# Triangular inverses without the trip through DRAM: one-hot products on TensorE, substitution on GpSimd, turns on VectorE

## The diff under test

The blocks no longer leave the chip. GpSimd picks each partition's own 16x16 block out of AT (`own_blocks`); TensorE multiplies it by 15 one-hot matrices (`spread_rows`), so that row r of a block stands in all 16 partitions of the block; ScalarE copies these rows out of PSUM in two parts (`copy_rows`); GpSimd substitutes on 128 partitions, with one column of the inverse in each (`invert`). VectorE turns the result into T16 in 32x32 squares (`turn_inverse`), and T is from there on made by VectorE transposes of U, not by products on TensorE. The loops of x32 and merge32 alternate over two groups of rows.

```diff
+    row_at, row_end = {}, [0, 0]
+    for n, some in enumerate(((0, 1, 2, 3, BASE - 3, BASE - 2), range(4, BASE - 3))):
+        for r in some:
+            row_at[r] = (n, row_end[n])
+            row_end[n] += HB * (BASE - 1 - r)
...
-            def blocks_out(f):
-                sp.wait_ge(at_done, f.it + 1)
-                for q in range(NQ):
-                    rows = slice(q * Q, (q + 1) * Q)
-                    sp.dma_start(a_dram[q].rearrange("h s t -> s h t"), AT[f.par][rows, :, rows]).then_inc(blk_out, 16)
-                sp.wait_ge(blk_out, 16 * NQ * (f.it + 1))
-                if f.it >= 1:
-                    sp.wait_ge(inv_step, INV * f.it)
-                for i in range(2):
-                    half = slice(i * BASE, (i + 1) * BASE)
-                    sp.dma_start(blk[i * NQ * HB:(i + 1) * NQ * HB], a_dram[:, :, half, half].rearrange("q h s t -> (q h) s t")).then_inc(blk_in, 16)
...
-                sp.wait_ge(inv_step, INV * (f.it + 1))
...
-                sp.dma_start(t_dram.rearrange("q h t j -> (q h) (t j)"),
-                             inv[0:NQ * HB, 0].rearrange("p t j -> p (t j)")).then_inc(inv_out, 16)
-                for i in range(2):
-                    half = slice(i * BASE, (i + 1) * BASE)
-                    sp.dma_start(u_dram[:, :, half, half].rearrange("q h j t -> (q h) j t"),
-                                 inv[i * NQ * HB:(i + 1) * NQ * HB, 1]).then_inc(inv_out, 16)
...
-                for q in range(NQ):
-                    sp.dma_start(T16[f.par][q * Q:q * Q + BASE], t_dram[q].rearrange("h t j -> t h j")).then_inc(t_in, 16)
-                for q in range(NQ):
-                    rows = slice(q * Q, (q + 1) * Q)
-                    sp.dma_start(U[f.par][rows, :, rows], u_dram[q].rearrange("h j t -> j h t")).then_inc(u_in, 16)
...
-            for cleared in (T64, T16[0], T16[1], U[0], U[1]):
+            for cleared in (T64, U[0], U[1]):
                 pool.memset(cleared[:], 0.0).then_inc(zeroed, 1)
-            pool.memset(eye[:], 0.0).then_inc(eye_done, 1)
-            pool.wait_ge(eye_done, 1)
-            pool.affine_select(out=eye[:], in_=eye[:], compare_op=ALU.not_equal, fill=1.0, base=0,
-                               pattern=[[-1, BASE], [1, BASE]], channel_multiplier=0).then_inc(eye_done, 1)
-            pool.wait_ge(eye_done, 2)
-            pool.wait_ge(ones_done, 1)
-            def unit(like, n):
-                return ones[0:n, 0:1].rearrange("p (a t) -> p a t", a=1).to_broadcast(like)
+            pool.tensor_tensor(eye[:], eye16[:], L16[:, 0, BASE:Q], ALU.add).then_inc(eye_done, 1)
+            for a in range(NBLK):
+                pool.tensor_copy(pick[:, :, a, :], ident[:, a * BASE:a * BASE + BASE - 1].rearrange("p (r n) -> p r n", n=1)
+                                 .to_broadcast([P, BASE - 1, BASE])).then_inc(picks, 1)
+            pool.wait_ge(low_set, 1)
+            pool.tensor_scalar(half_of[:, 0, :], low[:, 0:1].to_broadcast([P, BASE]), 1.0, None, ALU.add).then_inc(eye_done, 1)
+            pool.tensor_scalar(half_of[:, 1, :], low[:, 0:1].to_broadcast([P, BASE]), -1.0, None, ALU.mult).then_inc(eye_done, 1)
+            pool.wait_ge(eye_done, 3)
...
+            def own_blocks(f):
+                pool.wait_ge(at_done, f.it + 1)
+                if f.it >= 1:
+                    pool.wait_ge(blk_done, f.it)
+                if f.it >= 2:
+                    pool.wait_ge(wo_scaled, f.it - 1)
+                for q in range(NQ):
+                    rows = slice(q * Q, (q + 1) * Q)
+                    last = pool.tensor_tensor(own[rows].rearrange("p h n t -> p h (n t)"), AT[f.par][rows, :, rows],
+                                              half_of[rows].rearrange("p (a n) t -> p a (n t)", a=1).to_broadcast([Q, HB, Q]), ALU.mult)
+                    last.then_inc(own_done, 1)
+                pool.wait_ge(own_done, NQ * (f.it + 1))
+                if f.it >= 1:
+                    pool.wait_ge(rows_done, 2 * f.it)
+                pool.tensor_tensor(blk[:], own[:, :, 0, :], own[:, :, 1, :], ALU.add).then_inc(blk_done, 1)
...
+                pool.tensor_copy(inv[:], eye[:].rearrange("p (a t) -> p a t", a=1).to_broadcast([P, HB, BASE])).then_inc(inv_open, 1)
+                pool.wait_ge(inv_open, f.it + 1)
+                for r in range(BASE - 1):
+                    n, lo = BASE - 1 - r, sum(row_end[0:row_at[r][0]]) + row_at[r][1]
+                    pr = prod[:, 0:HB * n].rearrange("p (h t) -> p h t", t=n)
+                    pool.wait_ge(rows_copied, 2 * f.it + row_at[r][0] + 1)
+                    if r > 0:
+                        pool.wait_ge(inv_step, at + 2 * r)
+                    pool.tensor_tensor(pr, rowb[:, lo:lo + HB * n].rearrange("p (h t) -> p h t", t=n),
+                                       inv[:, :, r:r + 1].to_broadcast([P, HB, n]), ALU.mult).then_inc(inv_step, 1)
+                    pool.wait_ge(inv_step, at + 2 * r + 1)
+                    pool.tensor_tensor(inv[:, :, r + 1:BASE], inv[:, :, r + 1:BASE], pr, ALU.subtract).then_inc(inv_step, 1)
+                pool.wait_ge(inv_step, at + INV)
...
+                pool.tensor_tensor(V[:], inv[:].rearrange("p h (a t) -> p h a t", a=1).to_broadcast([P, HB, 2, BASE]),
+                                   half_of[:].rearrange("p (a n) t -> p a n t", a=1).to_broadcast([P, HB, 2, BASE]), ALU.mult).then_inc(v_done, 1)
+                pool.wait_ge(v_done, f.it + 1)
+                pool.wait_ge(zeroed, 3)
+                if f.it >= 2:
+                    pool.wait_ge(solved, 2 * (f.it - 1))
+                for q in range(NQ):
+                    rows = slice(q * Q, (q + 1) * Q)
+                    pool.tensor_copy(U[f.par][rows, :, q * Q:q * Q + BASE], V[rows, :, 0, :]).then_inc(ul_set, 1)
...
             def one(f, b, c, a):
+                if f is not None:
+                    own_blocks(f)
                 if a is not None:
                     spread_beta(a)
-                if b is not None:
-                    scale_w_out(b)
                 if f is not None:
                     invert(f)
+                if b is not None:
+                    scale_w_out(b)
...
+                pe.wait_ge(rows_copied, 2 * f.it + 2)
...
+            def spread_rows(f, n):
+                pe.wait_ge(blk_done, f.it + 1)
+                pe.wait_ge(picks, NBLK)
+                if n == 1:
+                    pe.wait_ge(rows_copied, 2 * f.it + 1)
+                for r in range(BASE - 1):
+                    of, at = row_at[r]
+                    if of == n:
+                        last = nc.tensor.matmul(bank[2][:, at:at + HB * (BASE - 1 - r)], pick[:, r].rearrange("p a n -> p (a n)"), blk[:, :, r + 1:BASE], start=True, stop=True)
+                last.then_inc(rows_done, 1)
...
-            def merge16_t(f, b):
-                pe.wait_ge(xm_done, 3 * b.it + 1)
+            def merge16(b):
+                pe.wait_ge(xm_done, XM * b.it + 1)
                 pe.wait_ge(halves, 2 * NQ)
-                pe.wait_ge(u_in, 16 * NQ * (b.it + 1))
-                if f is not None:
-                    pe.wait_ge(qsq_done, f.it + 1)
-                else:
-                    pe.wait_ge(wt_copied, 5)
-                for i in range(HB):
-                    for q in range(NQ - 1):
-                        rows = slice(q * Q, (q + 1) * Q)
-                        last = nc.tensor.matmul(bank[6][rows, i * Q:(i + 1) * Q], U[b.par][rows, i, rows], L16[rows, i, :],
-                                                start=True, stop=True)
-                last.then_inc(t_done, 1)
...
             def x32(b):
                 pe.wait_ge(t0_set, b.it + 1)
-                for q in (0, 2):
-                    rows, low = slice(q * Q, (q + 1) * Q), slice((q + 1) * Q, (q + 2) * Q)
-                    for i in range(HB):
+                for i in range(HB):
+                    for q in (0, 2):
+                        rows, low = slice(q * Q, (q + 1) * Q), slice((q + 1) * Q, (q + 2) * Q)
                         last = nc.tensor.matmul(bank[5][low, i * Q:(i + 1) * Q], AT[b.par][rows, i, low], T64[rows, i, 0:Q],
...
-                low = slice(Q, 2 * Q)
+                pe.wait_ge(xm_done, XM * b.it + 2)
                 for i in range(HB):
-                    last = nc.tensor.matmul(bank[7][low, i * Q:(i + 1) * Q], U[b.par][low, i, low], X32[low, i, :],
-                                            start=True, stop=True)
-                last.then_inc(t_done, 1)
-                for q in (0, 2):
-                    rows, low = slice(q * Q, (q + 1) * Q), slice((q + 1) * Q, (q + 2) * Q)
-                    for i in range(HB):
+                    for q in (0, 2):
+                        rows, low = slice(q * Q, (q + 1) * Q), slice((q + 1) * Q, (q + 2) * Q)
...
-                        pe.wait_ge(*((t0_set, b.it + 1), (u0_set, b.it + 1))[n])
+                        if n == 1:
+                            pe.wait_ge(u0_set, b.it + 1)
```

(123 more changed lines are left out.)

37 lines of the change are left out of this document (10 added, 27 removed).

## The program it belongs to

```python
# x: (16, 128, 256); 16 key heads, 32 value heads, K = V = 128
qkvz = hidden_states @ W_qkvz
...
mixed = _causal_conv_silu(jnp.concatenate([q, k, v], axis=-1), conv_weight)
...
beta = jax.nn.sigmoid(b_gate)
g = -jnp.exp(A_log) * jax.nn.softplus(a + dt_bias)
...
def step(S, xs):
    q_t, k_t, v_t, g_t, beta_t = xs
    S = S * jnp.exp(g_t)[..., None, None]
    pred = jnp.einsum('bhk,bhkv->bhv', k_t, S)
    delta = (v_t - pred) * beta_t[..., None]
    S = S + jnp.einsum('bhk,bhv->bhkv', k_t, delta)
    o_t = jnp.einsum('bhk,bhkv->bhv', q_t, S)
    return (S, o_t)
...
x = o * jax.nn.silu(zg)
var = jnp.mean(x * x, axis=-1, keepdims=True)
x = x * jax.lax.rsqrt(var + EPS) * (1.0 + norm_weight)
return x.reshape(b_, t_, VALUE_DIM) @ W_out
```

## The kernel as it stood

| | before |
|---|---|
| median of 3 runs | 332.2 us (331.77 to 333.99) |
| the profiled execution | 331.81 us, span of its slowest core 330.1 us |
| spans of the 8 cores | 314.6 to 330.1 us |
| busy: PE / DVE / ACT / POOL | 290.6 / 221.5 / 168.1 / 115.7 us (88 / 67 / 51 / 35%) |
| granted TensorE clock of that core | 0.941 |
| DMA packets | 60,075, of which 40,800 under 512 bytes |

### One profiled run, no edit

The page is one execution under the profiler, slowest core; times in us unless marked ns, Lnnn a source line. Parts: engine busy times, 40 slices in busy tenths (PEclk is TensorE's granted clock), DMA queues, the critical chain, the costliest instruction groups (busy, mean ns, idle before and its releaser), DMA issues. The chain is left out here.

```text
span 330.1 us, 9144 instructions; the slowest of 8 cores (314.6 to 330.1 us)
## 1 busy us (share of the span) xinstructions
PE 290.6 (88%) x3578; PEld 238.1 (72%) x3578; DVE 221.5 (67%) x572; ACT 168.1 (51%) x455; POOL 115.7 (35%) x301
## 2 busy tenths in 40 slices
PE   7874987689996999997999999999999997998983
PEld 6763665569775887886688788878877777886752
DVE  0469499659990999599429966993997342042683
ACT  1541487325851486266515943782585274222733
POOL 8022386074507251852361336505712720000000
PEclk9999899569997999999799999999999998589999
DMA  6247661391129113811552146218111220000000
GB/s 149 97 91 250 167 220 24 54 298 16 21 48 296 20 18 72 268 23 30 134 206 28 20 120 212 29 25 297 39 27 23 66 33 4 2 0 0 3 0 32
DMA packets 60075, 28.58 MB, mean 87 GB/s; under 512 B 40800, under 2 KB 55552, under 8 KB 60032
## 3 DMA queue, kind: packets, MB, share of 16 engines
q1 hardware_dynamic: 59440, 27.80, 31.9%
q10 hardware_dynamic: 592, 0.20, 0.3%
HBM read 25.72 MB, written 2.26 MB: 85 GB/s over the span
## 5 line engine op out<-in xcount | busy, mean ns | idle before, releaser
L988 DVE SCALAR_TENSOR_TENSOR conv<-bank,taps_w,conv 128x254 f32<-128x254 f32 (+2 forms) x192 | 77.1, 472 | 4.8 <-ACT conv L778 4.6
L464 PE MATMUL bank<-xT,w_in 128*128 128x256 f32 x256 | 65.8, 403 | 5.6 <-DMA w_in<-L_attn_W_qkvz 3.9
L417 POOL TENSOR_TENSOR prod<-blk,inv 64x15 f32<-64x15 f32 (+7 forms) x120 | 32.2, 268 | 93.1 <-DMA blk<-a_scratch 84.3
L464 PEld LDWEIGHTS bank<-xT,w_in 128*128 128x128 f32 x256 | 48.3, 198 | 13.5 <-DMA w_in<-L_attn_W_qkvz 4.3
L778 ACT ACTIVATE conv<-bank,taps_w 128x256 f32<-128x256 f32 x62 | 25.9, 468 | 44.4 <-PE bank L464 44.4
L419 POOL TENSOR_TENSOR inv<-inv,prod 64x15 f32<-64x15 f32 (+7 forms) x120 | 35.8, 298 | 9.4
L469 PE MATMUL bank<-w_in,xT 128*128 128x512 f32 x64 | 33.0, 641 | 0.5 <-DVE conv L988 0.5
L646 PE MATMUL bank<-wo,xgT 128*128 128x256 f32 x128 | 29.7, 385 | 0.3 <-ACT xgT L834 0.3
L392 POOL TENSOR_TENSOR diag<-ident,beta 128x1024 f32<-128x1024 f32 x8 | 15.2, 1896 | 37.2 <-DVE W L998 34.9
L791 ACT ACTIVATE mixed<-conv 128x512 f32<-128x512 f32 x32 | 20.0, 626 | 15.0 <-DVE conv L988 14.9
L646 PEld LDWEIGHTS bank<-wo,xgT 128*128 128x128 f32 x128 | 23.7, 190 | 3.7 <-ACT xgT L834 0.5
(11 more groups left out here) (195 smaller groups left out, 534.6 us busy)
## 6 DMA issues: line engine op xcount, KB each, us to landing
w_in<-L_attn_W_qkvz SPq DMA_DIRECT2D x16, 512.0 KB, 7.3
w_in<-L_attn_W_qkvz SPq DMA_DIRECT2D x16, 256.0 KB, 4.4
egb<-eg_scratch SPq DMA_DIRECT2D x16, 256.0 KB, 7.0
wo<-L_attn_W_out SPq DMA_DIRECT2D x8, 512.0 KB, 7.4
a_scratch<-AT SPq DMA_DIRECT2D x32, 32.0 KB, 2.0
U<-u_scratch SPq DMA_DIRECT2D x32, 32.0 KB, 2.1
w2s<-L_ffn_w SPq DMA_DIRECT2D x1, 704.0 KB, 9.1
w1s<-L_ffn_w SPq DMA_DIRECT2D x1, 640.0 KB, 7.4
```

Source lines behind the costliest of these rows:

```text
L417: pool.tensor_tensor(pr, col, row, ALU.mult).then_inc(inv_step, 1)
L464: last = nc.tensor.matmul(bank[j % 2][:, i * TOK:(i + 1) * TOK], w_in[f.par][:, k, tile_of(j, i), :], xT[:, k, :], start=(k == 0), stop=(k ...
L988: dve.scalar_tensor_tensor(out=z[:, seqs, s:T], in0=y[:, seqs, 0:T - s], scalar=taps_w[:, TAPS - 1 - s, ch:ch + 1], in1=z[:, seqs, s:T], o ...
```

## Forecast, written ahead of the run

The prediction took TensorE to bound the middle of the kernel. Its sum was 332 + 16 (seven steps of +1.3, six of +1.2) + 6 (start) - 6 (given back) = 348, called 346 us for overlap, range 334 to 357.

## Measured

Run time went up by 20.1%.

| | before | after |
|---|---|---|
| median | 331.8 us (328.96 to 333.99, 5 runs) | 397.1 us (393.8 to 410.3, 5 runs) |
| ratio to before | 1 | 1.201, 95% interval 1.189 to 1.213 |
| spans of the 8 cores | 314.6 to 330.1 us | 378.8 to 395.4 us |
| busy TensorE / VectorE / ScalarE / GpSimd | 290.6 / 221.5 / 168.1 / 115.7 us | 332.7 / 223.8 / 176.0 / 164.4 us |
| granted clock of the slowest core | 0.941 | 0.860 |

The forecast was 346 us, 334 to 357.

The account below looks back on a forecast made before the run.

Parts of the forecast that it names:

- the removed DRAM trip: Middle of the kernel: the old round trip of blocks and inverses, about 24 us, ends early; removing it frees almost nothing.
- the price of the waits: Output projection: it waits some 1.2 us more for ScalarE in each of six steps, with no term for the clock.
- the start: Before the loop's middle: GpSimd's later clearing of gb, +3 us, and a later projection in step 0, some 3 us.
- TensorE's own work: Each of seven steps: 15 products add about 3.6 us; dropped products and new loop order leave net +1.3 us.
- The wait for the copy: Output projection: ScalarE copies the second half of the rows before copy_out, so it waits some 1.2 us more, six steps.
- the wait for `low`: Start: GpSimd waits for `low`, written at 18.45, before clearing gb, done at 16.20 before; +3 us.
- the projection behind the row products: Step 0: project(3), at 24.6 us before, stands behind the first rows and GpSimd's four products; some 3 us later.
- The sum given back: 6 us taken off: the wait for T16 (2.1) and probably stalls without a visible releaser (4.0).
- the wait for T16: A wait in the kernel before that the change was to remove, giving back 2.1 us.
- stalls without a releaser: Stalls of 4.0 us in the kernel before, probably given back, taken to be helped by fewer small packets.
- The strongest way to the other side: Whole kernel: without 40,800 small packets all cores run like the quickest, base 316, ending near 326 us; no chance of its own.

## Review

### Why the prediction was wrong

The direction and the reason for it held: TensorE is full in the middle of the kernel, and the removed DRAM trip gives nothing back there. The size did not. The forecast was +14 us and the kernel lost 65. The step that failed is the price of the waits: the sum gave each new wait its length and nothing for the low clock behind it (3.0 us in a turn of the slowest core), it had no wait for the blocks in the turn (1.7 us), and it put the start at 6 us where it was 20.

**The main cause.** The new path puts TensorE behind GpSimd and ScalarE at three places of its fixed order (the first row products of the start, those of each turn, and the output projection), and with those waits it loses its clock: 38 of the 48 output projections in the turns took 5.2 to 6.7 us, and all 48 took 3.7 before. With the 15 products kept and the order changed so that TensorE hardly waits, the kernel took 351.0 us instead of 397.1 (ratio to before 1.060 instead of 1.201): 47 of the 65 us are the waits and the low clock that comes with them. On the slowest cores that is 14.8 us ahead of VectorE's second scan (there is one scan in each turn), 27.1 in the six turns from there to the last scan and 5.9 behind it. The waits went by another order of TensorE's and ScalarE's work, so no run separates the waits from the order itself. The other 18 us were not taken apart by a run. In the full turns they are TensorE's added work (31.5 us against 29.4). Ahead of the second scan 5.1 us are left, and behind the last 7.2, of which 5.2 are TensorE's waits for VectorE's transposes (below).

**One turn, accounted for.** A turn takes 29.4 us before, on a core at full clock. The products add 3.7; the merges without the products for T, and with loops that alternate two row groups, take off 2.1 (0.9 + 0.4 + 0.8 us in the order of time); the later L16 adds 0.3. That gives 31.3, and 31.5 was measured with the waits out. The wait for the blocks (1.7), the wait for ScalarE's copy (1.2) and the output projection at 1.2 GHz (6.7 for 3.7, so 3.0) make 37.2; the changed kernel's last four turns take 37.5 on its slowest core. (From the third scan on, turns take 34.5 to 40.9 us by core and turn: where the clock stays up behind both waits, 31.3 + 2.9 = 34.2 against 34.5 measured.)

**TensorE's own work was priced nearly right.** I said 3.6 us for the products and 1.3 net a turn. It was 3.7 and 1.6 (3.7 less 2.1). Fifteen such products put into the kernel before, read by nobody, lengthened its turn from 29.4 to 34.2 us, 1.0 of that being a wait of the experiment's own.

**The wait for the copy was sized right, its effect missed.** I said that ScalarE's copy of rows ahead of its copy of xgT would cost 1.2 us in six turns; the profile shows 1.17. That the projection behind the wait would run at the lower clock was no term of the sum. It is the largest part of a turn's loss beside the products: 3.0 us. The profile before already showed the price, on its slowest core:

```profile
157.35 0.25 PE L556 MATMUL bank<-U,L 32*32 32x16 f32 x7 [2.69 <-issue]
157.53 3.47 PE L469 MATMUL bank<-w_in,xT 128*128 128x512 f32 x4
160.79 1.29 PE L638 MATMUL bank<-ident,xg 128*128 128x128 f32 x8
```

Behind a stall of 2.69 us an input projection took 3.47 us that takes 1.98 in other turns, and the turn 33.9 us in place of 29.4: 2.7 us of stall and 1.8 of low clock. I took the 34 for the normal turn. In the Trainium skill, the page TensorE: Matmul & The Clock Gate (Part 1: The HAM clock gate) says that the array's clock is set to half when the engine has lately been too little busy. The trace agrees as far as it goes: behind waits of 1.7 and 1.2 us the granted clock is 0.54 on the slowest core, and with the waits out it is 1.00 through whole turns. But in 10 of 48 turns of the changed kernel the output projection ran at full clock behind the same waits.

**GpSimd's new work on the path was left out of the turn.** I counted its four products on the blocks only in the start. In each turn of the middle they take 3.97 us and the sum behind them 0.46, so the blocks are there 4.5 us after AT; TensorE's other work ends before that, and it waits 1.7. The four operations on 32 partitions cost 0.99 us each there (0.77 in the first two steps), for 256 elements in each partition; VectorE does as many elements, on 128 partitions and with two tensors in, in 0.47. The Trainium skill's GPSIMD Engine Reference (Performance versus the Vector engine) puts an operation with two inputs at about twice VectorE's time; here it is 2.1 times in the later turns and 1.6 in the first two steps, between operations that are not the same.

**The start was sized at a third.** I had 6 us, less some overlap. The second scan came 20 us later. I named both causes, the wait for `low` ahead of the clearing of gb (16.20 to 20.56) and the projection behind the row products, but took the second for 3 us. TensorE stood 12 us there, ScalarE got its projection at 44.5 instead of 26.5 us, and the products and projections behind that wait ran mostly at 1.2 GHz (4.01 us for the 18 records that take 2.19). With the start alone ordered otherwise, the whole kernel fell from a ratio of 1.201 to 1.177, about 8 us, since the turns behind it lost some of what it gained.

**The waits for T made by VectorE were no term of the sum.** The change makes T by VectorE's transposes of U and no longer by products of TensorE. I counted the products that go, and nothing for waiting on the transposes. In the later full turns TensorE has other work meanwhile. Behind the last scan, where fewer projections are left to fill in, it waits 1.33, 2.59 and 1.32 us for them, 5.2 us, where it waited for none before. They stayed in the run with the other waits out, which is still 7.2 us longer than before in that stretch (100.6 against 93.4). No run took them out, so this price is read from the trace alone.

**The sum given back doesn't show in the time.** I took off 6 us for the wait for T16 and for stalls without a releaser. Both are gone from the profile. On its slowest core the kernel before had two turns of 33.8 and 33.9 us among turns of 29.4, each with a stall of 2.7 us (one for a weight transfer, one without a releaser) and the low clock behind it. Those are gone too, but turns of 37.5 us with the new waits stand in their place. No run shows what had released the stalls, or that fewer small packets removed them.

**The strongest way to the other side fell.** It was that the 40,800 small packets make the slow cores slow. They are gone (1,728 left), and the cores still spread over 16.6 us (378.8 to 395.4), as over 15.5 before (314.6 to 330.1).

What stays open: which pattern of waits drops the clock. Neither of the two waits of a turn, shortened or removed alone, kept it up in every turn; with both out it stayed up in all 48 output projections. With both in it stayed up in 10 of 48 turns with all products, and in 17 of 48 with 13 products left out.

### What to carry to other kernels

Where one engine is full and works in a fixed order, price a new producer on a slower engine by when its result is there, not by its length: 4.5 us on GpSimd cost 1.7 us of waiting in each turn, and the clock cost more than the wait. Put the new work of the full engine behind work that it has anyway, and put the copies that it waits for first in their engine's order; here the same work in another order was 47 us shorter. Before you take a turn's length as the base, compare it over cores with the granted clock beside it: 29.4 us and 33.9 us were the same work, the second with a stall of 2.7 us and 1.8 us of low clock behind it.

### What the runs showed of the hardware that I had not expected

- Waits of 1.7 and 1.2 us, 5 us apart, with TensorE busy in between, were followed by a stretch at a granted clock of 0.54 (6.73 us for work of 3.72). On another core the same two waits were followed by a turn at 1.00.
- With the wait ahead of the projection gone and the other kept, turns at full clock (33.2 us) stood beside turns that lost 5.2 us to the low clock (38.4), more than the 3.0 of the turn with both waits. With both out, the full turns ran at 1.00.
- The one-hot products, of 120 down to 8 columns, cost 0.12 us a record: 12 records (120 to 96, and 16 and 8 columns) in 1.50 us, 18 (88 to 24 columns) in 2.19 us, like the 16 records of 128 columns in 1.95 us.
- The same four GpSimd operations took 3.08 us in the first two steps and 3.97 us in the middle of the kernel.
